# Layer 3 of a graph network: square sums and a negation on VectorE, node sums first in its turn and one group later, exponentials later in ScalarE's turn

## The chip, the cores and the metric

The kernel runs on one core of one Trainium2 chip. The metric is the device time of one execution in microseconds, from the first to the last instruction and what lies around them. The engines are named as in the profile: PE (TensorE), DVE (VectorE), ACT (ScalarE), POOL (GpSimd), SP (SyncE).

## The reference

Four layers on a graph of 12500 nodes with 64 features and 212500 edges (self loops among them), each with a residual: `x = x + layer(relu(layernorm(x)))`. Layer 1 is graph attention (a softmax over each node's edges), layer 2 a weighted sum over edges, layer 3 attention whose logits come from a small network, layer 4 a weighted sum with two projections. Layer 3 is the one that the change touches:

```python
x = concatenate([nodes[snd], nodes[rcv], edg], axis=-1)      # 64 + 64 + 16
q = x @ Wq + bq
h = _layer_norm(relu(x @ W0 + b0), g0, beta0)
h = _layer_norm(relu(h @ W1 + b1), g1, beta1)
logits = relu(h @ Wf + bf)
m = segment_max(logits, rcv);  e = exp(logits - m[rcv])
out = leaky_relu(segment_sum(q * (e / segment_sum(e, rcv)[rcv]), rcv))
```

A layer norm needs the mean square of 64 centred features per edge. That sum of squares is one of the things that the change moves.

## The kernel before

Edges are sorted by node and worked on in steps of 128; four steps make a **group** (`G = 4`), and there are 440 groups (`z.NG`). A tile of a group is 128 partitions by four steps.

Layer 3 has two parts. `mlp_nodes` handles the nodes themselves in 25 groups, fully unrolled. `mlp_edges` handles the edges in 440 groups, by `mlp_pipelined`, which calls `in_turns`. In each **turn** `t`, every engine goes through its own list of stages, in the order in which the list is written; a stage with lag `l` works on group `t - l`. Ten turns (`R2`) are unrolled into one iteration of a hardware loop. Engines are tied together by semaphores alone: `after(eng, sem, value)` waits until a semaphore has counted so many groups. So an engine's order within a turn is fixed by hand, and how the engines stand to each other follows from lags and counts.

The stages of a group, in the order of its data:

- SP loads the group's windows (`load_windows`), POOL gathers rows from a table in memory (`gather`, L1189), two steps at a time, with `guesses` (L1078, the first value of an inverse square root) between the two.
- DVE makes one-hot masks (L1326, L1337), PE turns them (L1254), ACT copies them (L1204, L1205).
- PE adds the receivers' rows by one-hot matmuls (`add_rows`, L1261 and L1263); DVE adds the gathered rows (`add_gathered`, L1365, L1366).
- PE turns the result (L1020), ACT copies it (`mlp_copy0`, L1030), PE multiplies by the first weights (`mlp_first`, L1040). ACT squares and sums: `mlp_square0`, four 128x64 activations with an accumulator each (L1052). DVE makes the variance (`variances`, L1071), POOL the guess, DVE one Newton step in three operations (`newton`, L1084, L1087, L1090), and `mlp_t` scales by it (L1099).
- The same for the second norm: PE turns (`mlp_turn1`, L1110), ACT copies (`mlp_copy1`, L1120), PE multiplies (`mlp_second`, L1129), ACT squares (`mlp_square1`, L1140, L1142), DVE makes the logit (L1151, L1153). One call of `variances`, `guesses` and `newton` serves the first norm of one group and the second norm of an older one.
- Softmax: ACT adds the mask (L1213), PE turns (L1276), DVE takes the maximum (L1330) and carries the peak along (L1349, L1353, L1356). PE brings the peaks to the edges (`peaks_of_edges`, L1283), ACT negates them (`minus_peaks_of_edges`, L1234), ACT takes the exponentials (`exp_logits`, L1222; `exp_peaks`, L1229).
- PE sums over edges (`sums`, L1292), and DVE folds that into the nodes' accumulator in four operations, each waiting for the one before (L1377, semaphore `sum_link`). Their addresses come from `load_blocks`, a load of block numbers into the engine's registers.

Lags before, in the order of each list. ACT: copy0 2, square1 5, mask 6, negation 7, exponentials 7, copy1 4, one-hots 0, square0 2, exp_peaks 7. PE: load_blocks 1, sums 8, add_rows 1, turn1 4, peaks 7, turn one-hots 0, turn logits 6, first 2, turn rows 1, second 4. DVE: one-hots and peaks 0 and 7, variances 3 and 5, load_blocks 8, add_gathered 1, node sums with Newton woven in 8, 3 and 5, mlp_t 3, logit 5.

Layer 1 (`softmax_edges`) has a loop of the same build, with L747 (a reduction), L714 (masks), L726 (node sums), L767 (negation, on DVE) and L629 (exponentials); it is not changed.

Of the kernel before, what the change touches and what calls it, by code (L numbers as in the profile page):

```python
# [1044 lines left out]
def mlp_square0(a, k, dev, g):  # L1045

    s, m = k.s, dev.m0 + g.n
    after(a, s.first_done, m + 1)
    after(a, s.var_done, dev.n0 + g.n - 1)
    hc = k.bank[5 + g.two].rearrange("p (g d) -> p g d", g=G)[:, :, D:2 * D]  # L1050
    for i in range(G):
        last = a.activation(k.sq0[:, i, :], hc[:, i, :], ACT.Square, accum_out=k.ss[:, g.two, 0, i:i + 1])  # L1052
    last.then_inc(s.sq_done[0], 1)


class Deviations:
# [5 lines left out]
    def turn(self, g0, g1):  # L1062
        return self.n0 + (g0.n if g0 else g1.n + 2)

    def variances(self, v, g0, g1):
        k, s = self.k, self.k.s
        if g0:
            after(v, s.sq_done[0], self.m0 + g0.n + 1)
        if g1:
            after(v, s.sq_done[1], self.m0 + g1.n + 1)  # L1070
        v.tensor_scalar(k.var[:], k.ss[:, (g0 or g1).two], 1.0 / D, EPS_MLP, ALU.mult, ALU.add).then_inc(s.var_done, 1)  # L1071
# [8 lines left out]
    def newton(self, v, g0, g1):  # L1080

        k, s, n = self.k, self.k.s, self.turn(g0, g1)
        after(v, s.guess_done, n + 1)
        v.tensor_tensor(k.yy[:], k.guess[:], k.guess[:], ALU.mult).then_inc(s.newton_link, 1)  # L1084
        yield
        after(v, s.newton_link, 3 * n + 1)
        v.scalar_tensor_tensor(k.zz[:], k.yy[:], -0.5, k.var[:], ALU.mult, ALU.mult).then_inc(s.newton_link, 1)  # L1087
        yield
        after(v, s.newton_link, 3 * n + 2)
        v.scalar_tensor_tensor(k.rstd[:], k.zz[:], 1.5, k.guess[:], ALU.add, ALU.mult).then_inc(s.newton_link, 1)  # L1090
        yield


def mlp_t(v, k, dev, g):
    s, m, two = k.s, dev.m0 + g.n, g.two
    after(v, s.first_done, m + 1)
    after(v, s.newton_link, 3 * (dev.n0 + g.n + 1))
# [36 lines left out]
def mlp_square1(a, k, dev, g):  # L1134

    s, m = k.s, dev.m0 + g.n
    after(a, s.second_done, m + 1)
    after(a, s.var_done, dev.n0 + g.n + 1)
    after(a, s.logit_done, m - 1)
    a.activation(k.dots[:, g.two], second_p(k)[:, :, D], ACT.Copy)  # L1140
    for i in range(G):
        last = a.activation(k.sq1[:, i, :], second_p(k)[:, i, 0:D], ACT.Square, accum_out=k.ss[:, g.two, 1, i:i + 1])  # L1142
    last.then_inc(s.sq_done[1], 1)


def mlp_logit(v, k, dev, g, out):

    s, m, two = k.s, dev.m0 + g.n, g.two
    after(v, s.sq_done[1], m + 1)
    after(v, s.newton_link, 3 * (dev.n0 + g.n + 3))  # L1150
# [5 lines left out]
def mlp_edges(nc, z, k):  # L1156
# [7 lines left out]
    me_p = bank[7][:, 3 * P:3 * P + G]  # L1164
    dev = Deviations(k, first, first + 2)
# [4 lines left out]
    with nc.Block() as block:  # L1170
# [13 lines left out]
        def _(pool):  # L1184
            def gather(g, half):
# [8 lines left out]
                ((0,), lambda g: gather(g, 0)), ((3, 5), lambda g0, g1: dev.guesses(pool, g0, g1)),  # L1194
# [3 lines left out]
        def _(a):  # L1198
# [32 lines left out]
            def minus_peaks_of_edges(g):  # L1231
                after(a, s.me_done, g.c + 1)
                after(a, s.ph_done, g.c - 1)
                a.activation(k.nme[:, g.two], me_p, ACT.Copy, scale=-1.0).then_inc(s.nme_done, 1)  # L1234

            mlp_pipelined(a, z, [
                ((2,), lambda g: mlp_copy0(a, k, first + g.n)), ((5,), lambda g: mlp_square1(a, k, dev, g)),
                ((6,), mask_logits), ((7,), minus_peaks_of_edges), ((7,), exp_logits),
                ((4,), lambda g: mlp_copy1(a, k, first + g.n)),
                ((0,), copy_one_hots), ((2,), lambda g: mlp_square0(a, k, dev, g)), ((7,), exp_peaks)])  # L1240

        @block.tensor
        def _(pe):
# [51 lines left out]
            def second(g):  # L1295
                after(pe, s.nme_done, g.c - 2, alone=True)
                mlp_second(pe, k, first + g.n)
# [541 lines left out]
```

## Time and profile before

| | before |
|---|---|
| median of 3 runs | 15458.76 us (15442.37 to 15459.96) |
| the profiled execution's own time | 15454.6 us |
| its span | 15452.5 us |
| mean granted TensorE clock | 0.774 |
| busy: PE / DVE / ACT / POOL | 53% / 60% / 32% / 60% |

The span goes through the layers one after another. The layer 3 node part runs from about 8890 to 9035 us, the edge loop from about 9035 to 12760 us. A view of places gives start, duration, engine, line and operation of single instructions, with the idle time of the engine ahead of them and what ended it; "issue" means that the profile shows nothing that was waited for. Shares over the whole span mix layers with different limits, so the rows that matter are those of the edge loop.

### The profile page before, as it was taken

What the parts mean: (1) busy time and instruction counts of PE and PEld (TensorE: products, weight loads), DVE (VectorE), ACT (ScalarE), POOL (GpSimd) and SP (SyncE); (2) the same over time, 40 slices, a digit from 0 to 9 for tenths busy, and PEclk for the clock granted to TensorE, in tenths of its full rate; (3) what the DMA queues carried; (4) which work ended last, traced back from release to release, by engine and by line L of the source; (5) the groups of instructions that cost most, each with busy time, mean ns of one, the idle gap of its engine ahead of it and who ended that gap; (6) DMA issues with size and microseconds to landing.
All of it is one profiled execution on the core that took longest, in us unless ns stands there. A gap on an engine that the chain in (4) does not pass through costs nothing. (4 is left out here: it accounts for less than half of the span.)

```text
span 15452.5 us, 302331 instructions
## 1 busy us (share of the span) xinstructions
PE 8234.7 (53%) x49436; PEld 7128.8 (46%) x49437; DVE 9293.5 (60%) x36229; ACT 4904.3 (32%) x24016; POOL 9258.2 (60%) x9198
## 2 busy tenths in 40 slices
PE   2000000277777744444447688888888882333334
PEld 1000000277777744444447666667666672333333
DVE  9999998377777773333336745555555555444441
ACT  1022221355555521111110066666666660000001
POOL 0177777766666637777760056666666663777771
PEclk9999999988888865555559889998999995555555
DMA  0000000111111121111113221111111121111112
GB/s 17 11 15 14 15 15 13 23 29 29 29 29 29 29 24 34 34 34 34 34 39 93 77 54 37 37 37 37 37 37 37 37 36 32 27 27 27 27 27 23
DMA packets 1532024, 493.75 MB, mean 32 GB/s; under 512 B 1300270, under 2 KB 1419878, under 8 KB 1531470
## 3 DMA queue, kind: packets, MB, share of 16 engines
q0 software_dynamic: 279040, 306.31, 8.9%
q1 hardware_dynamic: 1252430, 182.60, 7.8%
q14 instruction: 517, 4.24, 0.1%
q8 instruction: 37, 0.61, 0.0%
HBM read 393.00 MB, written 98.20 MB: 32 GB/s over the span
## 5 line engine op out<-in xcount | busy, mean ns | idle before, releaser
L548 POOL DMA_INDIRECT recd_dram<-rec,pos_st x1680 | 1701.3, 1013 | 1209.4 <-ACT pos_st L471 696.2
L595 POOL DMA_INDIRECT rows<-xl_dram,win x1760 | 1676.8, 953 | 989.4 <-DMA win<-recd_dram 510.4
L804 POOL DMA_INDIRECT recs_dram<-rows,place x1760 | 1729.8, 983 | 713.8 <-issue 506.5
L958 POOL DMA_INDIRECT rows<-h_dram,win x1760 | 1671.1, 949 | 724.2 <-issue 534.7
L1189 POOL DMA_INDIRECT rows<-a_dram,win x1760 | 1698.8, 965 | 491.9 <-issue 484.9
L651 PE MATMUL bank<-identb,shared 128*128 128x128 bf16 x1760 | 190.8, 238 | 3015.7 <-DVE shared L729 3012.7
L971 PE MATMUL bank<-rows,ph 128*128 128x64 f32 x3520 | 853.4, 424 | 1533.7 <-DMA rows<-h_dram,win 1533.7
L971 PEld LDWEIGHTS bank<-rows,ph 128*128 128x128 f32 x3520 | 783.5, 327 | 1603.6 <-issue 1603.6
L651 PEld LDWEIGHTS bank<-identb,shared 128*128 128x128 bf16 x1760 | 118.2, 104 | 3039.9 <-issue 3038.9
L1078 POOL TENSOR_TENSOR guess<-var,half 128x8 f32<-128x8 f32 x469 | 779.6, 1662 | 924.8 <-PE bank L1292 511.6
L987 DVE TENSOR_SCALAR ph<-iota,lo,win 128x128 f32<-128x128 f32 x1760 | 499.7, 347 | 896.4 <-PE bank L971 896.3
L380 DVE TENSOR_TENSOR_SCAN acc<-acc,shared 128x168 int32<-128x168 uint8 x1980 | 1012.0, 552 | 0.0
L629 ACT ACTIVATE ph<-eh,nme 128x128 f32<-128x128 f32 x1760 | 562.5, 390 | 1291.1 <-DVE nme L767 1282.7
L852 DVE TENSOR_TENSOR lo<-win,b 128x4 f32<-128x4 f32 x440 | 72.0, 164 | 1495.6 <-DMA win<-recd_dram 1495.6
L830 PE MATMUL bank<-identb,shared 128*128 128x128 bf16 x1760 | 257.5, 300 | 1213.1 <-DVE shared L856 1213.1
L843 PE MATMUL bank<-tab,shared 128*128 x3520 | 863.8, 427 | 56.6 <-DVE rows L865 50.6
L843 PEld LDWEIGHTS bank<-tab,shared 128*128 128x128 f32 x3520 | 783.6, 328 | 167.3 <-issue 167.0
L465 ACT ACTIVATE rec<-attr_in 128x48 f32<-128x48 f32 x560 | 136.7, 244 | 2272.3 <-DMA recd_dram<-rec,pos_st 1756.3
L1365 DVE TENSOR_TENSOR hs<-bank,rows 128x256 f32<-128x256 f32 x440 | 186.8, 425 | 1044.9 <-PE bank L1263 1030.5
L1573 ACT ACTIVATE hs<-shared 128x256 f32 (+1 forms) x25 | 10.4, 416 | 2353.8 <-DMA shared<-h_dram 2292.6
L830 PEld LDWEIGHTS bank<-identb,shared 128*128 128x128 bf16 x1760 | 152.9, 126 | 1283.0 <-issue 1283.0
L1263 PEld LDWEIGHTS bank<-tab,shared 128*128 128x128 f32 x3520 | 599.9, 241 | 288.3 <-issue 288.3
(257 smaller groups left out, 26723.2 us busy)
## 6 DMA issues: line engine op xcount, KB each, us to landing
win<-recd_dram SPq DMA_DIRECT2D x5280, 10.5 KB
shared<-recs_dram SPq DMA_DIRECT2D x520, 134.0 KB, 2.1
rows<-xl_dram,win POOLq DMA_INDIRECT x1760
recs_dram<-rows,place POOLq DMA_INDIRECT x1760
rows<-a_dram,win POOLq DMA_INDIRECT x1760
win<-recs_dram SPq DMA_DIRECT2D x1760, 1.5 KB
rows<-h_dram,win POOLq DMA_INDIRECT x1760
recd_dram<-rec,pos_st POOLq DMA_INDIRECT x1680
```

The source lines that it names most:

```text
L380: v.tensor_tensor_scan(o.run, o.same[:, 0:cc], o.same[:, 0:cc], o.base[:, ds(b, 1)], ALU.add, ALU.bypass).then_inc(s.rank_link[key], 1)
L548: pool.indirect_dma_start(k.recd_dram, bass.IndirectOffsetOnAxis(ap=k.pos_st[:, half, c:c + 1].bitcast(U32), axis=0), k.rec[:, half, c, :] ...
L595: pool.indirect_dma_start(k.rows[:, g.at, i, columns], None, k.xl_dram, bass.IndirectOffsetOnAxis(ap=k.win[:, g.at, i, 0:1].bitcast(U32), ...
L629: last = a.activation(k.ph[:, g.two, i, :], k.eh[:, g.at % 4, i, :], ACT.Exp, bias=k.nme[:, g.two, i:i + 1])
L804: pool.indirect_dma_start(k.recs_dram, bass.IndirectOffsetOnAxis(ap=k.place[:, g.at, i:i + 1].bitcast(U32), axis=0), k.rows[:, g.at, i, 0: ...
L843: last = pe.matmul(z_p(g.two)[:, i, :], k.hotT[:, g.at, i, :], k.tab[:, ds(b, 1), 0:D].rearrange("p a d -> p (a d)"), start=True, stop=True)
L958: pool.indirect_dma_start(k.rows[:, g.at, i, 0:D], None, table, bass.IndirectOffsetOnAxis(ap=k.win[:, g.at, i, 0:1].bitcast(U32), axis=0)) ...
L971: last = pe.matmul(sum_p(g)[:, i, :], weighted[:, g.two, i, :], k.rows[:, g.at, i, 0:D], start=True, stop=True)
L987: last = v.tensor_scalar(weighted[:, g.two, i, :], k.iota[:], k.lo[:, g.two, i:i + 1], k.win[:, g.at, i, 2:3], ALU.is_equal, ALU.mult)
L1078: pool.tensor_tensor(k.guess[:], k.var[:], k.half[:], ALU.pow).then_inc(s.guess_done, 1)
L1189: pool.indirect_dma_start(k.rows[:, g.at, i, 0:2 * D], None, k.a2_dram, bass.IndirectOffsetOnAxis(ap=k.win[:, g.at, i, 0:1].bitcast(U32), ...
L1263: last = pe.matmul(bank[0][:, i * 2 * D:(i + 1) * 2 * D], k.hotT[:, g.at, i, :], k.tab[:, ds(b, 1), :].rearrange("p a d -> p (a d)"), star ...
```

## The change

All in layer 3, in both parts:

- `mlp_square0` and `mlp_square1` square 128x256 in one activation, without accumulators. The sums over 64 features go to DVE: new functions `mlp_sums0` and `mlp_sums1`, one `tensor_reduce` each, with semaphores `ss_done`. `k.ss` has one copy, not two; `k.sq1` has two, not one.
- The negation of the peaks goes from ACT to DVE; `me_p` lies in another bank.
- Newton's three operations are a stage of their own (with `Links`: each waits for the one before), no longer woven into the node sums. The node sums carry `mlp_sums1` and `variances` instead.
- DVE's turn begins with `mlp_sums0`, `load_blocks` and the node sums, whose lag goes from 8 to 10.
- Lags of the softmax go up by one: logit 6, mask 7, turn logits 7, peaks 8, exponentials 8, PE's sums 9. `exp_peaks` and `exp_logits` stand behind `copy1` in ACT's turn, ahead of `square0` and the one-hots.
- PE's order: load_blocks, sums, add_rows, turn1, peaks, first, turn logits, turn rows, turn one-hots, second.

```diff
-def mlp_square0(a, k, dev, g):
-    s, m = k.s, dev.m0 + g.n
+def mlp_square0(a, k, two, m):
+    s = k.s
     after(a, s.first_done, m + 1)
-    after(a, s.var_done, dev.n0 + g.n - 1)
...
-    for i in range(G):
-        last = a.activation(k.sq0[:, i, :], hc[:, i, :], ACT.Square, accum_out=k.ss[:, g.two, 0, i:i + 1])
-    last.then_inc(s.sq_done[0], 1)
+    after(a, s.ss_done[0], m)
...
+    a.activation(k.sq0[:], hc, ACT.Square).then_inc(s.sq_done[0], 1)
+def mlp_sums0(v, k, m):
+    s = k.s
+    after(v, s.sq_done[0], m + 1)
+    v.tensor_reduce(k.ss[:, 0], k.sq0[:], AX, ALU.add).then_inc(s.ss_done[0], 1)
+def mlp_sums1(v, k, two, m):
+    s = k.s
+    after(v, s.sq_done[1], m + 1)
+    v.tensor_reduce(k.ss[:, 1], k.sq1[:, two], AX, ALU.add).then_inc(s.ss_done[1], 1)
...
+        link = Links(v, s.newton_link, 3)
+        link.run(n)
+        link(v.tensor_tensor(k.yy[:], k.guess[:], k.guess[:], ALU.mult))
+        link(v.scalar_tensor_tensor(k.yy[:], k.yy[:], -0.5, k.var[:], ALU.mult, ALU.mult))
+        link(v.scalar_tensor_tensor(k.rstd[:], k.yy[:], 1.5, k.guess[:], ALU.add, ALU.mult))
...
             mlp_pipelined(a, z, [
-                ((2,), lambda g: mlp_copy0(a, k, first + g.n)), ((5,), lambda g: mlp_square1(a, k, dev, g)),
-                ((6,), mask_logits), ((7,), minus_peaks_of_edges), ((7,), exp_logits),
-                ((4,), lambda g: mlp_copy1(a, k, first + g.n)),
-                ((0,), copy_one_hots), ((2,), lambda g: mlp_square0(a, k, dev, g)), ((7,), exp_peaks)])
+                ((2,), lambda g: mlp_copy0(a, k, first + g.n)), ((7,), mask_logits),
+                ((5,), lambda g: mlp_square1(a, k, g.two, first + g.n)), ((4,), lambda g: mlp_copy1(a, k, first + g.n)),
+                ((8,), exp_peaks), ((8,), exp_logits), ((2,), lambda g: mlp_square0(a, k, g.two, first + g.n)),
+                ((0,), copy_one_hots)])
...
             def peaks_of_edges(g):
                 after(pe, s.now_done, g.c + 1, alone=True)
-                after(pe, s.sq_done[1], first + (min(g.n + 3, z.NG) if isinstance(g.n, int) else g.n + 3), alone=True)
+                after(pe, s.nme_done, g.c, alone=True)
...
                 after(pe, s.ph_done, g.c + 1, alone=True)
                 after(pe, s.sum_link, g.c * G, alone=True)
+                after(pe, s.nme_done, g.c + 1, alone=True)
...
             mlp_pipelined(pe, z, [
-                ((1,), load_blocks), ((8,), sums), ((1,), add_rows),
-                ((4,), lambda g: mlp_turn1(pe, k, first + g.n, first + z.NG)), ((7,), peaks_of_edges),
-                ((0,), turn_one_hots), ((6,), turn_logits), ((2,), lambda g: mlp_first(pe, k, g.two, first + g.n)),
-                ((1,), turn_rows), ((4,), second)])
+                ((1,), load_blocks), ((9,), sums), ((1,), add_rows),
+                ((4,), lambda g: mlp_turn1(pe, k, first + g.n, first + z.NG)), ((8,), peaks_of_edges),
+                ((2,), lambda g: mlp_first(pe, k, g.two, first + g.n)), ((7,), turn_logits), ((1,), turn_rows),
+                ((0,), turn_one_hots), ((4,), lambda g: mlp_second(pe, k, first + g.n))])
...
+            def minus_peaks_of_edges(g):
+                after(v, s.me_done, g.c + 1)
+                after(v, s.ph_done, g.c - 1)
+                v.tensor_scalar(k.nme[:, g.two], me_p, -1.0, None, ALU.mult).then_inc(s.nme_done, 1)
 
-            def sums_and_newton(old, g0, g1):
+            def sums_and_squares(old, g0, g1):
+
+                if g0:
+                    mlp_sums0(v, k, first + g0.n)
                 if old:
+                    load_blocks(old)
                     after(v, s.cc_done, old.c + 1)
                     after(v, s.s_done, old.c + 1)
                     nodes = [k.acc[:, ds(b, 1), :].rearrange("p a d -> p (a d)") for b in blocks]
-                steps = dev.newton(v, g0, g1) if g0 or g1 else None
                 for i in range(G):
                     if old:
                         after(v, s.sum_link, old.c * G + i)
                         v.scalar_tensor_tensor(nodes[i + 1], nodes[i], k.cc[:, old.two, i:i + 1], sum_p[:, i, :],
                                                ALU.mult, ALU.add).then_inc(s.sum_link, 1)
-                    if steps and i < 3:
-                        next(steps)
+                    if g1 and i == 0:
+                        mlp_sums1(v, k, g1.two, first + g1.n)
+                    if (g0 or g1) and i == 1:
+                        dev.variances(v, g0, g1)
 
             mlp_pipelined(v, z, [
-                ((0, 7), one_hots_and_peaks), ((3, 5), lambda g0, g1: dev.variances(v, g0, g1)), ((8,), load_blocks),
-                ((1,), add_gathered), ((8, 3, 5), sums_and_newton), ((3,), lambda g: mlp_t(v, k, dev, g)),
-                ((5,), lambda g: mlp_logit(v, k, dev, g, k.e[:, g.at]))])
+                ((10, 3, 6), sums_and_squares), ((0, 8), one_hots_and_peaks), ((1,), add_gathered),
+                ((3, 6), lambda g0, g1: dev.newton(v, g0, g1)), ((8,), minus_peaks_of_edges),
+                ((3,), lambda g: mlp_t(v, k, g.two, first + g.n)),
+                ((6,), lambda g: mlp_logit(v, k, g.two, k.e[:, g.at], first + g.n))])
```

In `mlp_nodes` the same functions are called; there DVE's turn begins with `mlp_sums0`, `mlp_sums1` and `variances`, ahead of L1543, L1550 and L1551, and `newton` stands behind these.

## Rows read from the trace of the kernel before

**Rows 1.** Stretch 10000 to 11000 us: busy PE, PEld, DVE, ACT, POOL; clock, DMA, GB/s.

```profile
10000.00:11000.00 1000.00, 859.72 (x5523) 698.48 (x5522) 548.75 (x2590) 666.47 (x3655) 649.33 (x589) 0.91 0.16 37
```

**Rows 2.** The places of line L1365, once per group: duration min, median, max in ns.

```profile
L1365 DVE TENSOR_TENSOR hs<-bank,rows x440: 423/425/426, 9042.4 to 12755.6; 128x256 f32<-128x256 f32 x147
```

**Rows 3.** Waits, 10000 to 11000 us: us in total, times, longest.

```profile
ACT nme L1234 <- PE bank L1283: 309.4, 117, 4.9
...
PE bank L1020 <- ACT hT L1120: 40.8, 110, 0.4
```

**Rows 4.** Timeline: start, duration, instruction, idle before; one turn and two later starts.

```profile
10002.90 1.08 PE L1292 MATMUL bank<-rows,ph 128*128 128x65 f32 x8 [0.82 <-issue]
...
10005.87 0.42 DVE L1365 TENSOR_TENSOR hs<-bank,rows 128x256 f32<-128x256 f32 x1 [2.02 <-PE bank L1263]
...
10006.22 0.41 DVE L1366 TENSOR_TENSOR rows<-bank,rows 128x256 f32<-128x256 f32 x1
...
10006.55 0.27 DVE L1377 SCALAR_TENSOR_TENSOR acc<-acc,cc,bank 128x65 f32 x1
...
10006.82 0.17 ACT L1234 ACTIVATE nme<-bank 128x4 f32<-128x4 f32 x1 [2.09 <-PE bank L1283]
...
10006.97 0.28 DVE L1377 SCALAR_TENSOR_TENSOR acc<-acc,cc,bank 128x65 f32 x1
...
10007.03 1.28 ACT L1222 ACTIVATE ph<-eh,nme 128x128 f32<-128x128 f32 x4
...
10008.21 0.45 ACT L1120 ACTIVATE hT<-bank,w1b 128x256 f32<-128x256 f32 x1
...
10008.81 0.41 PE L1020 MATMUL bank<-ident,hs 128*128 128x128 f32 x2 [0.37 <-ACT hT L1120]
...
10010.08 0.38 ACT L1030 ACTIVATE hT<-bank 128x256 f32<-128x256 f32 x1
...
10010.65 1.22 PE L1292 MATMUL bank<-rows,ph 128*128 128x65 f32 x8 [0.82 <-issue]
...
10015.29 0.42 DVE L1365 TENSOR_TENSOR hs<-bank,rows 128x256 f32<-128x256 f32 x1 [3.68 <-PE bank L1263]
```

**Rows 5.** One microsecond after that pause: PE busy, clock, DMA share, GB/s.

```profile
10012.00:10013.00 1.00, 1.00 (x2) 0.50 0.18 20
```

**Rows 6.** Groups by line, 9000 to 12500 us: busy, mean ns, idle before.

```profile
L1052 ACT ACTIVATE sq<-bank 128x64 f32<-128x64 f32 x1648 | 334.7, 217 | 17.8 <-PE bank L1040 17.5
L1052 ACT ACTIVATION_READ_ACCUMULATOR sq<-bank 128x1 f32 x1648 | 329.4, 206 | 0.0
```

**Rows 7.** Timeline of layer 1's loop: negation and exponentials, reduction, load, node sum, PE's pauses.

```profile
3500.12 0.38 PE L651 MATMUL bank<-identb,shared 128*128 128x128 bf16 x4 [1.94 <-DVE shared L729]
...
3501.11 0.16 DVE L767 TENSOR_SCALAR nme<-bank 128x4 f32<-128x4 f32 x1
...
3501.30 1.28 ACT L629 ACTIVATE ph<-eh,nme 128x128 f32<-128x128 f32 x4 [2.76 <-DVE nme L767]
...
3502.59 0.42 DVE L747 TENSOR_REDUCE e<-sq 128x4 f32<-128x256 f32 x1
...
3503.44 0.16 DVE L714 TENSOR_TENSOR lo<-win,b 128x4 f32<-128x4 f32 x1 [0.43 <-issue]
3503.87 0.28 DVE L726 SCALAR_TENSOR_TENSOR acc<-acc,cc,bank 128x65 f32 x1 [0.28 <-DVE lo L714]
...
3505.85 0.58 PE L651 MATMUL bank<-identb,shared 128*128 128x128 bf16 x4 [1.65 <-DVE shared L729]
```

**Rows 8.** Timeline of the node part: first of Newton's three operations, and what follows them.

```profile
8954.02 0.17 DVE L1084 TENSOR_TENSOR yy<-guess 128x8 f32<-128x8 f32 x1 [1.87 <-POOL guess L1078]
...
8954.68 0.42 DVE L1099 TENSOR_TENSOR t<-bank,rstd 128x256 f32<-128x256 f32 x1
```

**Rows 9.** Stretch of layer 1's loop: PE busy, granted clock, DMA share, GB/s.

```profile
3500.00:3600.00 100.00, 76.32 (x535) 0.83 0.17 29
```

More of the change, by code:

```diff
@@ L1067, in variances @@
         if g0:
-            after(v, s.sq_done[0], self.m0 + g0.n + 1)
+            after(v, s.ss_done[0], self.m0 + g0.n + 1)
         if g1:
-            after(v, s.sq_done[1], self.m0 + g1.n + 1)
-        v.tensor_scalar(k.var[:], k.ss[:, (g0 or g1).two], 1.0 / D, EPS_MLP, ALU.mult, ALU.add).then_inc(s.var_done, 1)
+            after(v, s.ss_done[1], self.m0 + g1.n + 1)
+        v.tensor_scalar(k.var[:], k.ss[:], 1.0 / D, EPS_MLP, ALU.mult, ALU.add).then_inc(s.var_done, 1)
     def guesses(self, pool, g0, g1):
@@ L1083, in newton, with mlp_t @@
         after(v, s.guess_done, n + 1)
[L1084 to L1095, printed above, removed]
+        link = Links(v, s.newton_link, 3)
[3 more added lines that the diff above has]
+        link(v.scalar_tensor_tensor(k.rstd[:], k.yy[:], 1.5, k.guess[:], ALU.add, ALU.mult))
+        link.end()
+def mlp_t(v, k, two, m):
+    s = k.s
     after(v, s.first_done, m + 1)
-    after(v, s.newton_link, 3 * (dev.n0 + g.n + 1))
     after(v, s.hT_p_done[1], m)
@@ L1131, in mlp_second, with mlp_square1, mlp_logit @@
     last.then_inc(s.second_done, 1)
-def mlp_square1(a, k, dev, g):
-    s, m = k.s, dev.m0 + g.n
+def mlp_square1(a, k, two, m):
+    s = k.s
     after(a, s.second_done, m + 1)
-    after(a, s.var_done, dev.n0 + g.n + 1)
+    after(a, s.ss_done[1], m - 1)
     after(a, s.logit_done, m - 1)
[L1140 to L1148, printed above, removed]
+    a.activation(k.dots[:, two], second_p(k)[:, :, D], ACT.Copy)
+    a.activation(k.sq1[:, two], second_p(k)[:, :, 0:D], ACT.Square).then_inc(s.sq_done[1], 1)
+def mlp_logit(v, k, two, out, m):
+    s = k.s
     after(v, s.sq_done[1], m + 1)
-    after(v, s.newton_link, 3 * (dev.n0 + g.n + 3))
     v.tensor_tensor(k.dot[:], k.dots[:, two], k.rstd[:, 1], ALU.mult).then_inc(s.dot_done, 1)
@@ L1163, in mlp_edges @@
     sum_p = bank[3][:, 0:G * (D + 1)].rearrange("p (g d) -> p g d", g=G)
-    me_p = bank[7][:, 3 * P:3 * P + G]
-    dev = Deviations(k, first, first + 2)
+    me_p = bank[3][:, 3 * P:3 * P + G]
+    dev = Deviations(k, first, first + 3)
     def loaded(g):
@@ L1485, in _ @@
             unrolled(groups, [
-                ((3,), lambda g: mlp_copy0(a, k, g.n)), ((6,), lambda g: mlp_square1(a, k, dev, g)),
+                ((3,), lambda g: mlp_copy0(a, k, g.n)), ((6,), lambda g: mlp_square1(a, k, g.two, g.n)),
                 ((1,), copy_a), ((5,), lambda g: mlp_copy1(a, k, g.n)),
-                ((0,), copy_turned), ((3,), lambda g: mlp_square0(a, k, dev, g))])
+                ((0,), copy_turned), ((3,), lambda g: mlp_square0(a, k, g.two, g.n))])
         @block.sync
@@ L1533, in _ @@
             pool.wait_ge(s.half_set, 1)
-            unrolled(groups, [((4, 6), lambda g0, g1: dev.guesses(pool, g0, g1))])
+            unrolled(groups, [((4, 7), lambda g0, g1: dev.guesses(pool, g0, g1))])
         @block.vector
@@ L1551, in own_rows @@
                 v.tensor_tensor(q_st(g), kept(g)[:, :, D:], a_st(g)[:, :, D:], ALU.add).then_inc(s.zs_done, 1)
-            def newton(g0, g1):
-                for _ in dev.newton(v, g0, g1):
-                    pass
             unrolled(groups, [
-                ((1,), keep_b), ((2,), own_rows), ((4, 6), lambda g0, g1: dev.variances(v, g0, g1)), ((4, 6), newton),
-                ((4,), lambda g: mlp_t(v, k, dev, g)), ((6,), lambda g: mlp_logit(v, k, dev, g, k.eself[:, g.n * G:(g.n + 1) * G]))])
+                ((4,), lambda g: mlp_sums0(v, k, g.n)), ((7,), lambda g: mlp_sums1(v, k, g.two, g.n)),
+                ((4, 7), lambda g0, g1: dev.variances(v, g0, g1)), ((1,), keep_b), ((2,), own_rows),
+                ((4, 7), lambda g0, g1: dev.newton(v, g0, g1)), ((4,), lambda g: mlp_t(v, k, g.two, g.n)),
+                ((7,), lambda g: mlp_logit(v, k, g.two, k.eself[:, g.n * G:(g.n + 1) * G], g.n))])
 def last_nodes(nc, io, z, k):
@@ L1766, in build @@
         k.sq0 = sb("sq0", [P, G, D])
-        k.sq1 = sb("sq1", [P, G, D])
-        k.tmp, k.lr = k.sq0[:].rearrange("p g d -> p (g d)"), k.sq1[:].rearrange("p g d -> p (g d)")
+        k.sq1 = sb("sq1", [P, 2, G, D])
+        k.tmp, k.lr = k.sq1[:, 0].rearrange("p g d -> p (g d)"), k.sq1[:, 1].rearrange("p g d -> p (g d)")
         k.t1 = sb("t1", [P, G, D])
@@ L1771, in build @@
         k.dot = sb("dot", [P, G])
-        k.ss = sb("ss", [P, 2, 2, G])
-        k.var, k.half, k.guess, k.yy, k.zz, k.rstd = [sb(t, [P, 2, G]) for t in ("var", "half", "guess", "yy", "zz", "rstd")]
+        k.ss, k.var, k.half, k.guess, k.yy, k.rstd = [sb(t, [P, 2, G]) for t in ("ss", "var", "half", "guess", "yy", "rstd")]
         k.s = named(
```

15 lines of the change are left out of this document (4 added, 11 removed).

## Prediction

> **What bounds the kernel now.** I read the stretch of the edge loop of layer 3 first (busy time of each engine in one millisecond), then the places of one line that runs once per group, then the waits, then the timeline of one turn. In the millisecond, PE is busy 860 of 1000 us at a mean clock of 0.91, while DVE, ACT and POOL are at 549 to 666 [rows 1]. L1365 runs once per group: 440 times, from 9042.4 to 12755.6 us [rows 2]. So a turn takes (12755.6 - 9042.4) / 439 = 8.46 us, and the loop 440 x 8.46 = 3722 us of the span of 15452.5.
>
> The longest sum of waits is ACT's: nme waits for PE's L1283, 309.4 us in 117 turns [rows 3]. That is idleness, and costs nothing while ACT is ahead. The wait that costs is PE's own: L1020 waits for ACT's L1120 in 110 of 117 turns, 0.37 us each [rows 3]. The timeline of one turn at full clock shows the rest [rows 4]. PE starts its node sums (L1292) at 10002.90 and the next ones at 10010.65: a turn of **7.75 us**. In it PE is idle 0.37 us ahead of L1020 and 0.82 us ahead of L1292, where its queue loads the block numbers; the rest is matmuls. So PE sets the pace, and DVE waits for it (2.02 us ahead of L1365).
>
> What lies between 7.75 and the mean of 8.46 is mostly the clock. After PE's pause at the end of a turn the granted clock can fall to half (0.50, the 1.2 GHz level) [rows 5]. The next L1365 is then at 10015.29, 9.42 us after the one at 10005.87, which is **1.67 us more than at full clock** [rows 4].
>
> **The change, part by part.**
>
> Squares. ACT now does four 128x64 squares with an accumulator read after each: 217 + 206 ns, partly overlapped, twice per group [rows 6]. After, it does one 128x256 each time; the nearest row is ACT's 128x256 read of the same memory, 0.38 us (L1030) [rows 4]. ACT gains at least 2 x 0.4 us a turn, and the 0.17 us of nme [rows 4]. ACT waits 2.09 us ahead of nme anyway, so nothing of that is on the path by itself.
>
> DVE takes two 128x4 from 128x256 reductions. Layer 1 has this very form, L747, 0.42 us [rows 7]. The negation takes 0.16 us (L767) [rows 7]. Together 1.0 us a turn on an engine that is busy 0.55 of the time [rows 1]: with 4.7 us of work in 8.46 it would fit, if it lay beside other work. Newton's three small operations are no longer woven into the node sums. The same three in a row take 8954.68 - 8954.02 = 0.66 us to the next operation [rows 8].
>
> The orders and the lags decide where all this lies. I followed the semaphore counts of the new order. Turn by turn:
>
> - PE's sums (now nine groups behind) wait for sum_link of the group ten behind. DVE does that group in the **same** turn (lag 10). Before, both had lag 8, and PE waited for what DVE had done a turn earlier.
> - DVE's turn begins with mlp_sums0 of the group three behind, and that waits for ACT's square0, which ACT does a turn earlier (lag 2), but now **after** exp_logits.
> - exp_logits waits for nme of the same turn, now an operation of DVE that stands behind add_gathered and Newton; add_gathered waits for PE's add_rows of the same turn; and add_rows stands behind PE's sums.
>
> So the waits close into a ring with exactly one turn in it, and no turn can be shorter than the ring. Its links, at full clock:
>
> 1. PE's sums and add_rows, from L1292 to the start of L1365: 10005.87 - 10002.90 = 2.97 us [rows 4].
> 2. L1365 and L1366 to DVE's next operation: 10006.55 - 10005.87 = 0.68 [rows 4].
> 3. Newton, three in a row: 0.66 [rows 8]. POOL's guess is ready by then, as var now comes early in the turn.
> 4. nme to the first exponential: 3501.30 - 3501.11 = 0.19 [rows 7].
> 5. Four exponentials to ACT's next operation: 10008.21 - 10007.03 = 1.18 [rows 4].
> 6. square0 of 128x256: 0.38 [rows 4], and some 0.07 to wake DVE: 0.45.
> 7. mlp_sums0's start to the first node sum, with load_blocks between them. In layer 1 the reduction L747, the load and L714 lead to the first L726: 3503.87 - 3502.59 = 1.28 [rows 7]. L714 is not there in the new order, so I take 1.2. The bounds are 0.85 (only as far as L714) and 1.4.
> 8. The four node sums. They follow each other every 0.42 us (L1377) [rows 4]. mlp_sums1 (0.42) comes behind the first, which makes that step some 0.62; var comes behind the second. 0.62 + 0.43 + 0.43 + 0.28 = 1.76, and 0.24 for PE's three waits ahead of its sums (PE needs 0.15 from L1120's end at 10008.66 to L1020 [rows 4]). 2.0, between 1.7 and 2.3.
>
> Sum: 2.97 + 0.68 + 0.66 + 0.19 + 1.18 + 0.45 + 1.2 + 2.0 = **9.33 us**, between 8.6 and 10.1 with all bounds at one end. PE's own work in the turn is 7.75 - 0.37 = 7.38 us, its load included, so PE now pauses: some 9.33 - 6.56 = 2.8 us ahead of its sums, its load (0.82) inside the pause. Copy1 is early enough in the new order that the wait of 0.37 us goes away; it saves nothing, since PE is not the bound.
>
> The clock. PE's pause before was 0.82 us plus 0.37 us, and the clock was 0.91. Layer 1 has a coupling of the same kind, and PE idles 1.65 to 1.94 us in one piece in each turn of 6; there the clock is 0.83 at 76% busy [rows 7, 9]. So I expect 0.80 to 0.85 here: 1 - 0.82 = 0.18, or 36% of the time at half clock, 3.5 us of a turn. If that falls on link 1 it costs up to the 1.67 us of the row above; where it falls on PE's later work, the pause absorbs it. I take 0.8 us a turn, bounds 0.2 and 1.6.
>
> The Trainium skill, page "TensorE: Matmul & The Clock Gate", section "Loop structure matters more than you think", says that waits between matmuls let the array go cold. It speaks against this change, which puts a longer pause into each turn, and the row of the fallen clock agrees in kind [rows 5]; the term above goes by the rows alone.
>
> The end of an unrolled iteration of ten turns costs each engine a branch. DVE's stands in its slack now. In the new order little slack is left ahead of mlp_sums0: nme starts 2.97 + 0.68 + 0.66 = 4.31 us into the ring, mlp_t and the two operations of the logit follow it, and link 6 ends at 6.13. I add 0.1 us a turn (0 to 0.3).
>
> The node part of layer 3 changes too. There DVE waits 1.87 us for POOL's guess in each of its 25 turns [rows 8]; with var first that cover improves, but PE is already busy most of that part. Gain 0 to 20 us, taken as 10. The two more turns of lag are mostly empty and cost some 5 us. No DMA is added; the gathers and window loads keep lag 0, but they wait for s_done and negT_done ten groups back, and sums are one group later now, which leaves one turn less of slack for the gathers. At the waits of before there was much more, so I cost it at nothing; without that cover POOL's four gathers of 0.95 us would join the ring.
>
> **The sum.** 9.33 + 0.8 + 0.1 = 10.23 us; x 440 = 4501 us, against 3722: +779. With -10 and +5: +774. On the profiled execution's own 15454.6 us that gives 16229; the median of the runs is 4 us above it: **16230 us**, 5.0% slower.
>
> **Rivals.**
>
> *The load of the block numbers runs ahead.* DVE could fetch them while mlp_sums0 still waits, which takes 0.8 us out of link 7. Then the turn is 8.53 + 0.6 + 0.1 = 9.23 us, 4061 us, +339 - 5: some 15790 us. Against it: in layer 1, L714 starts 0.43 us after L747 has ended, with only "issue" as its reason, though nothing it needs is late [rows 7]. So the load begins once the reduction has begun. The Trainium skill, page "TensorE: Matmul & The Clock Gate", table at its head, gives VectorE a queue of 8 in strict order, by which a front end could work ahead; the row shows that a register load gains little by it. Chance 0.12.
>
> *PE stays the bound, and the turn gets faster.* If the ring were shorter than 7.4 us, all that is left is the wait of 0.37 us that goes: 440 x 0.37 = 163 us, and a few pauses fewer: 15290 us, down to 15200. The place is PE's L1020, the price 0.37, and it decides once the ring is below 7.38 us, that is, if one link is met a turn earlier than I count or if links 7 and 8 together take 1.2 us, not 3.2. For it: PE is 86% busy now and only its own waits cost. Against it: each link has its row, and the lags leave no turn between. Chance 0.06.
>
> *It cancels.* The ring comes out near 8.4 with the clock nearly full. Chance 0.03: it needs all low bounds at once.
>
> *The clock costs more.* PE's pause lets the clock fall in nearly every turn just as sums and add_rows start: 9.33 + 1.6 + 0.3 = 11.2 us, +1215, some 16670 us. Chance 0.12.
>
> **How the numbers follow.** The forecast (turn 9.7 to 10.8 us, 16000 to 16480) has 0.67. The range takes in the first rival and most of the last: 15770 to 16650; left out are the faster case, the cancelling one and the far end of the last. Faster by over 0.2% (31 us, about what a measurement of this kernel can tell from no change): 0.06; within it 0.02; slower 0.92.
>
> **What would show it.** Right: L1365 every 10 us or so; PE idle over 2 us ahead of L1292 with a node sum (the new L1377) as its releaser; DVE idle ahead of mlp_sums0's reduction with ACT's square0 as releaser; the wait of L1020 for L1120 gone; clock 0.80 to 0.85 in the loop; the other layers unchanged. Wrong: PE's matmuls close together with turns of 7.4 us (second rival), or a first node sum less than 0.6 us after mlp_sums0 (first rival), or a turn of which another link, the gathers say, is the last.

## The result and the profile after

| | before | after |
|---|---|---|
| median of 3 runs | 15458.76 us | 16665.09 us (16648.68 to 16682.16) |
| ratio | | 1.0777, 95% interval 1.0762 to 1.0792 |
| span of the profiled execution | 15452.5 us | 16646.7 us |

The change makes the kernel 7.8% slower. The forecast was 5.0% slower, with a range that ended at 16650 us: the time lies 15 us above it. One execution of the kernel before, beside the last experiments, took 28922 us at a granted clock of 0.307 and is left out of every comparison.

First the same views as before. The stretch of one millisecond of the edge loop (busy PE, PEld, DVE, ACT, POOL; clock, DMA share, GB/s), and the places of the line that runs once per group, now L1360:

```profile
10000.00:11000.00 1000.00, 799.38 (x4175) 680.07 (x4173) 499.33 (x2217) 411.11 (x1421) 490.19 (x444) 0.74 0.13 28
```

```profile
L1360 DVE TENSOR_TENSOR hs<-bank,rows x440: 424/425/426, 9049.3 to 13932.3; 128x256 f32<-128x256 f32 x147
```

A turn now takes (13932.3 - 9049.3) / 439 = 11.12 us, against 8.46 [rows 2]. Times 440 that is 4894 against 3722 us: 1172 of the 1194 us that the span has grown. All four engines are busy for a smaller part of the time than before [rows 1], and the clock went from 0.91 to 0.74. The waits of the same millisecond that matter for the argument (total, times, longest):

```profile
PE bank L1291 <- DVE acc L1380: 199.4, 88, 4.8
...
DVE ss L1056 <- ACT sq L1050: 84.8, 81, 1.4
ACT ph L1225 <- DVE nme L1366: 82.2, 89, 1.6
...
DVE nme L1366 <- PE bank L1281: 27.2, 41, 1.1
...
ACT sq L1050 <- PE bank L1040: 11.1, 29, 0.4
```

PE waits for DVE, DVE for ACT and ACT for DVE in nearly every turn, as the ring has it. PE waits 2.3 us a turn for DVE's node sums (L1380); in the same millisecond of the kernel before it waited only for copy1 (L1120) and for its own load. The wait for copy1 is gone, as foreseen.

The timeline of one turn at full clock shows all links (start, duration, instruction, idle before):

```profile
10283.07 1.08 PE L1291 MATMUL bank<-rows,ph 128*128 128x65 f32 x8 [1.29 <-DVE acc L1380]
...
10284.89 1.06 PE L1261 MATMUL bank<-tab,shared 128*128 x8
...
10286.04 0.42 DVE L1360 TENSOR_TENSOR hs<-bank,rows 128x256 f32<-128x256 f32 x1 [0.75 <-issue]
...
10287.31 0.16 DVE L1366 TENSOR_SCALAR nme<-bank 128x4 f32<-128x4 f32 x1
...
10287.51 1.28 ACT L1225 ACTIVATE ph<-eh,nme 128x128 f32<-128x128 f32 x4 [0.74 <-DVE nme L1366]
...
10288.69 0.36 ACT L1050 ACTIVATE sq<-bank 128x256 f32<-128x256 f32 x1
...
10289.09 0.42 DVE L1056 TENSOR_REDUCE ss<-sq 128x4 f32<-128x256 f32 x1 [0.92 <-ACT sq L1050]
...
10290.16 0.28 DVE L1380 SCALAR_TENSOR_TENSOR acc<-acc,cc,bank 128x65 f32 x1 [0.65 <-issue]
...
10291.10 0.71 DVE L1380 SCALAR_TENSOR_TENSOR acc<-acc,cc,bank 128x65 f32 x2
...
10292.07 1.08 PE L1291 MATMUL bank<-rows,ph 128*128 128x65 f32 x8 [2.70 <-DVE acc L1380]
```

From one L1291 to the next it is 10292.07 - 10283.07 = **9.00 us**. L1360 starts 0.09 us after the end of PE's add_rows (L1261), although its row puts the wait down to "issue". And a slow turn, further on in the loop, of which the granted clock of single microseconds tells the cause (PE busy, clock, DMA share, GB/s):

```profile
11012.91 1.94 PE L1291 MATMUL bank<-rows,ph 128*128 128x65 f32 x8 [4.68 <-DVE acc L1380]
...
11018.50 0.42 DVE L1360 TENSOR_TENSOR hs<-bank,rows 128x256 f32<-128x256 f32 x1 [3.87 <-PE bank L1261]
```

```profile
11010.00:11011.00 1.00, 0.00 (x0) 1.00 0.17 24
...
11012.00:11013.00 1.00, 0.09 (x1) 0.50 0.00 0
```

Early in PE's pause the clock is still whole; when the sums start it is at half, and it stays there through PE's sums and add_rows (0.50 until 11018). This first link takes 11018.50 - 11012.91 = 5.59 us instead of 2.97.

The starts of these instructions, subtracted from each other for every turn of the middle of the loop, give the links one by one, in us:

| link | forecast | at full clock | mean of all turns |
|---|---|---|---|
| 1: PE's sums to L1360 | 2.97 | 2.98 | 4.56 |
| 2, 3: add_gathered, Newton, to nme | 1.34 | 1.26 | 1.56 |
| 4: nme to exponentials | 0.19 | 0.20 | 0.20 |
| 5: exponentials to square0 | 1.18 | 1.18 | 1.34 |
| 6: square0 to mlp_sums0 | 0.45 | 0.39 | 0.58 |
| 7, 8: mlp_sums0 to PE's sums | 3.2 | 2.97 | 3.00 |
| turn | 9.33 | 8.98 | 11.24 |

The ring is what the forecast said, 0.35 us shorter. What it had too small stands in the last column: 1.58 us more in link 1, 0.30 where nme waits for PE's L1281, 0.16 where square0 waits for PE's L1040. All three go with PE at half clock: in the 105 of 420 turns without half clock in it, link 1 takes 2.98 us, and in the 110 turns that have half clock all through it, 5.56. Links 2 and 3 take 1.31 and link 5 takes 1.18 us in those 105 turns, 1.64 and 1.39 in the others. The waits for L1281 and L1040 are the last two rows of the list above.

### The profile page after: what moved, and what is told of

Same layout as the page of the kernel before. It is cut to its first block and busy times, and to the rows that moved or that the text cites. A ratio compares the mean times of both kernels' runs of the same rounds, so it can differ in the third digit from the quotient of the medians.

```text
span 16646.7 us, 296552 instructions
## 1 busy us (share of the span) xinstructions
PE 8933.9 (54%) x49436; PEld 7849.0 (47%) x49437; DVE 9745.6 (59%) x37607; ACT 4428.7 (27%) x17066; POOL 9257.9 (56%) x9200
## 5 line engine op out<-in xcount | busy, mean ns | idle before, releaser
L548 POOL DMA_INDIRECT recd_dram<-rec,pos_st x1680 | 1701.1, 1013 | 1210.4 <-ACT pos_st L471 697.5
L651 PEld LDWEIGHTS bank<-identb,shared 128*128 128x128 bf16 x1760 | 120.0, 105 | 3049.4 <-issue 3048.0
L971 PEld LDWEIGHTS bank<-rows,ph 128*128 128x128 f32 x3520 | 783.5, 328 | 1603.4 <-issue 1603.4
L1291 PE MATMUL bank<-rows,ph 128*128 128x65 f32 x3520 | 627.4, 336 | 1003.3 <-DVE acc L1380 1001.1
L1291 PEld LDWEIGHTS bank<-rows,ph 128*128 128x128 f32 x3520 | 566.9, 244 | 1077.4 <-issue 1077.4
L1261 PEld LDWEIGHTS bank<-tab,shared 128*128 128x128 f32 x3520 | 750.3, 295 | 382.0 <-issue 382.0
L1360 DVE TENSOR_TENSOR hs<-bank,rows 128x256 f32<-128x256 f32 x440 | 186.9, 425 | 1249.7 <-issue 1071.0
L843 PEld LDWEIGHTS bank<-tab,shared 128*128 128x128 f32 x3520 | 783.9, 328 | 139.2 <-issue 138.6
L1126 ACT ACTIVATE hT<-bank,w1b 128x256 f32<-128x256 f32 x465 | 220.5, 474 | 2173.3 <-PE bank L1116 2173.2
```

The source lines that it names most:

```text
L548: pool.indirect_dma_start(k.recd_dram, bass.IndirectOffsetOnAxis(ap=k.pos_st[:, half, c:c + 1].bitcast(U32), axis=0), k.rec[:, half, c, :] ...
L843: last = pe.matmul(z_p(g.two)[:, i, :], k.hotT[:, g.at, i, :], k.tab[:, ds(b, 1), 0:D].rearrange("p a d -> p (a d)"), start=True, stop=True)
L971: last = pe.matmul(sum_p(g)[:, i, :], weighted[:, g.two, i, :], k.rows[:, g.at, i, 0:D], start=True, stop=True)
L1261: last = pe.matmul(bank[0][:, i * 2 * D:(i + 1) * 2 * D], k.hotT[:, g.at, i, :], k.tab[:, ds(b, 1), :].rearrange("p a d -> p (a d)"), star ...
```

## The experiments

Where a turn "at full clock" is given, it is the median of the distances between two starts of the once-per-group line with no half clock between them. A "mean turn" is the distance from its first to its last start, over 439. Where no interval is given, a time is that of one execution; the other executions of the kernel before, beside these runs, took 15453 to 15483 us on several chips.

### The load of block numbers out of the ring

```diff
+                if old:
+                    load_blocks(old)
                 if g0:
                     mlp_sums0(v, k, first + g0.n)
                 if old:
-                    load_blocks(old)
```

> The changed kernel with one edit: in DVE's turn the load of the block numbers stands ahead of mlp_sums0 instead of behind it. Theory (a ring of waits with one turn in it, of which the load is a link of about 0.7 us): DVE then loads while it would wait for ACT's square0, the first node sum starts some 0.5 us after mlp_sums0 instead of 1.2, the shortest turns fall from 9.0 to about 8.3 us, and the time from 16650 to about 16330 us (16200 to 16450). Rival (the turn is long because of DVE's added work, or because of PE's half clock alone): the load was not on the path, the time stays at 16650, within 60 us.

Measured: 16155.67 us, mean turn 9.99 us, 8.25 us at full clock. The load was in the ring: 0.74 us shorter at full clock (the theory said 9.0 to 8.3). The whole gain, 1.13 us a turn, is larger than the link that was taken out. PE's pause is shorter too, and the share of the loop at half clock fell with it from 0.50 to 0.44. So **here a shorter ring pays twice**; my expectation missed that, and the time lies 44 us below its range.

### Square0 ahead of the exponentials

```diff
-                ((8,), exp_peaks), ((8,), exp_logits), ((2,), lambda g: mlp_square0(a, k, g.two, first + g.n)),
+                ((2,), lambda g: mlp_square0(a, k, g.two, first + g.n)), ((8,), exp_peaks), ((8,), exp_logits),
```

> The changed kernel with one edit: in ACT's turn square0 stands ahead of exp_peaks and exp_logits. Theory (ring): the four exponentials (1.18 us) and the negation leave the ring, but square0 then waits for PE's mlp_first, some 4.8 us after PE's sums at full clock, so the ring becomes 4.85 + 0.45 + 3.2 = 8.5 us instead of 9.0; where PE is at half clock mlp_first comes later and nothing is gained. Shortest turns 8.4 to 8.6 us, time 16400 us (16200 to 16600). Rival (DVE's added work is the cost): 16650, within 60 us.

Measured: 16405.81 us, as the theory of the ring had it; 8.29 us at full clock (8.4 to 8.6 were foreseen), mean 10.58. The new link shows in the waits, PE's mlp_first ahead of square0, nearly two microseconds in each turn:

```profile
ACT sq L1050 <- PE bank L1040: 183.2, 93, 2.9
```

Taking the exponentials out of the ring lets in more of PE's stages, up to mlp_first, and PE's stages take longer when the clock is at half. At full clock this edit saves as much as the first, but on the whole only half of it.

### The node sums at the end of DVE's turn

```diff
-                ((10, 3, 6), sums_and_squares), ((0, 8), one_hots_and_peaks), ((1,), add_gathered),
+                ((3, 6), squares), ((0, 8), one_hots_and_peaks), ((1,), add_gathered),
...
-                ((6,), lambda g: mlp_logit(v, k, g.two, k.e[:, g.at], first + g.n))])
+                ((6,), lambda g: mlp_logit(v, k, g.two, k.e[:, g.at], first + g.n)), ((9,), node_sums)])
```

> The changed kernel with one part undone: DVE's node sums (and their load of block numbers) stand at the end of its turn at lag 9, so PE's sums wait for what DVE did a turn earlier; both square sums and the variance stand alone at the head of the turn. The square sums and the negation stay on DVE. Theory (ring): the ring is open, PE sets the pace again with 7.4 to 8.0 us at full clock and shorter pauses, so the granted clock in the loop comes back to about 0.9; mean turn 8.0 to 8.8 us, time 15450 us (15200 to 15650). Rival (square sums and negation on DVE are what costs): most of the loss stays, over 16200 us.

Measured: 15651.73 us; mean turn 8.82, 7.77 at full clock, clock 0.83 in the millisecond. Of the 1206 us that the change costs, the place and the lag of the node sums hold 1013 (with them, mlp_sums1 and the variance leave their place between the node sums), while the squares and the negation stay on DVE. The rival is out. But the theory was too hopeful: the time lies just above its range, the clock is 0.83 and not 0.9, and PE still waits for DVE:

```profile
PE bank L1291 <- DVE acc L1384: 114.1, 77, 1.8
DVE acc L1384 <- issue: 102.3, 112, 1.2
```

The ring is not open. By the order of the stages it lacks only exponentials, square0 and mlp_sums0, and it now goes through DVE's turn from add_gathered to the node sums, with the load of block numbers ahead of them ("issue").

### Matmuls that fill PE's pause

```diff
+            def filler(g):
+                after(pe, s.z_kept, g.n, alone=True)
+                for _ in range(3):
+                    pe.matmul(bank[0][:, 0:4 * D], k.ident[:], k.w1c[:].rearrange("p a d -> p (a d)"), start=True, stop=True)
...
-                ((1,), load_blocks), ((9,), sums), ((1,), add_rows),
+                ((1,), load_blocks), ((1,), filler), ((9,), sums), ((1,), add_rows),
```

> The changed kernel with three more matmuls of 256 columns per turn (about 1.3 us at full clock) in PE's pause ahead of its node sums, into a bank that is written anew right after; their result is not used. Theory (the term that I had too small is the clock: PE's pause lets it fall in most turns, and PE's stages at half clock then lengthen the ring): with the pause cut to about half the granted clock in the loop rises from 0.75 to over 0.9, the mean turn falls from 11.1 to about 9.6 us, time about 15990 us (15800 to 16250), though PE does more. Rival (the half clock is only a companion of the pause, the ring's links on DVE and ACT are longer than the row of 9.0 us shows): the time stays or grows, 16600 to 17000 us.

Measured: 16098.08 us, 567 us **less with more work**. Full-clock turns are 8.99 us as in the changed kernel, to the hundredth, so the ring itself is untouched. What changed is the clock, 0.89 against 0.74:

```profile
10000.00:11000.00 1000.00, 868.83 (x5310) 741.00 (x5311) 565.77 (x2510) 457.96 (x1600) 557.00 (x503) 0.89 0.14 31
```

The mean turn fell from 11.12 to 9.85 us. At least 1.27 us a turn of the changed kernel is therefore the price of the clock, and that with a clock that is still not whole. The prediction had 0.8 for all of it.

### The square sums alone

The kernel before, with both squares as one activation each and both reductions on DVE, right ahead of its variance; lags and orders as before.

```diff
-    for i in range(G):
-        last = a.activation(k.sq0[:, i, :], hc[:, i, :], ACT.Square, accum_out=k.ss[:, g.two, 0, i:i + 1])
-    last.then_inc(s.sq_done[0], 1)
+    a.activation(k.sq0[:], hc, ACT.Square).then_inc(s.sq_done[0], 1)
```

> The kernel before with the square sums alone moved: one 128x256 square on ACT each, two reductions on DVE in front of its variance; all orders and lags as before. Theory (the loss is the ring of orders and lags, not the added work of DVE): PE still sets the pace; DVE's reductions, some 0.8 us a turn, lie in its wait for PE's add_rows (2.0 us). Full-clock turn 7.8 us as before, time within 1% of before, 15350 to 15600 us. Rival (the work on DVE costs): over 15800 us.

Measured: 15474.75 us, beside 15475.42 for the kernel before on the same chip. Moving 0.8 us a turn of square sums to DVE costs nothing there, as DVE waits longer than that for PE. The negation was moved alone in no run.

### The node sums first, alone

The kernel before with the node sums first in DVE's turn, at lag 9, and Newton in a row.

```diff
-                ((0, 7), one_hots_and_peaks), ((3, 5), lambda g0, g1: dev.variances(v, g0, g1)), ((8,), load_blocks),
-                ((1,), add_gathered), ((8, 3, 5), sums_and_newton), ((3,)
+                ((9,), node_sums), ((0, 7), one_hots_and_peaks), ((3, 5), lambda g0, g1: dev.variances(v, g0, g1)),
+                ((1,), add_gathered), ((3, 5), newton), ((3,)
```

> The kernel before with the node sums alone moved: load_blocks and the four node sums stand first in DVE's turn at lag 9 (PE's sums keep lag 8, so they wait for DVE in the same turn), Newton's three steps in a row after add_gathered. Squares, negation and ACT's order as before. Theory: this alone closes a ring: PE's sums and add_rows 2.97, add_gathered 0.68, Newton 0.66, mlp_t and logit 0.8, load 1.2, four node sums 1.6, back to PE 0.25: 8.1 us at full clock instead of 7.8, with PE pausing 1.5 us in one piece, so the clock falls more often: granted clock in the loop 0.82 to 0.87, mean turn 9.0 to 9.5 us, time 15700 to 15950 us. Rival (the ring needs ACT's exponentials and square0 in it to matter): 15480, within 100 us.

Measured: 15613.71 us, 138 us slower than the kernel before on the same chip (15475.42). The theory's 15700 to 15950 is missed, and so is the rival's. PE does wait for DVE in nearly every turn:

```profile
PE bank L1292 <- DVE acc L1382: 126.9, 112, 3.9
```

Yet full-clock turns are 7.78 us, no longer than before: I had put this ring at 8.1. The trace has this ring, but shorter: L1292 at 10007.07, L1365 at 10010.05, the first node sum at 10012.90 and the next L1292 at 10014.84, 7.77 us in all. The stretch from L1365 to the first node sum takes 2.85 us, where the expectation had 3.34. That is no longer than PE's own 7.75 us. The loss sits elsewhere. Nine of ten turns take 8.2 to 8.4 us on average in both kernels; the one in which the hardware loop goes round takes 13.24 instead of 10.12 us. DVE idles some 3 us there, and with the node sums first, PE waits behind that. The same thing shows in the changed kernel, whose tenth turn takes 13.88 us against 10.9 of the others, with DVE idle ahead of mlp_sums0 for no reason but "issue":

```profile
11009.80 0.42 DVE L1056 TENSOR_REDUCE ss<-sq 128x4 f32<-128x256 f32 x1 [2.76 <-issue]
```

### PE's load of block numbers hidden

If PE sets the pace of the kernel before, its idle 0.82 us ahead of the sums should be worth 0.8 us a turn. The order of the matmuls stays; only the turn begins earlier in it, with the load.

```diff
-                ((1,), load_blocks), ((8,), sums), ((1,), add_rows),
+                ((1,), load_blocks), ((2,), turn_rows), ((5,), second), ((8,), sums), ((1,), add_rows),
...
-                ((0,), turn_one_hots), ((6,), turn_logits), ((2,), lambda g: mlp_first(pe, k, g.two, first + g.n)),
-                ((1,), turn_rows), ((4,), second)])
+                ((0,), turn_one_hots), ((6,), turn_logits), ((2,), lambda g: mlp_first(pe, k, g.two, first + g.n))])
```

> The kernel before with PE's order turned within itself: its turn begins with load_blocks, then turn_rows and second of the older group (lags 2 and 5), so the load of block numbers (1.0 us of PE's queue) runs while mlp_first's matmuls are still under way. Theory (PE sets the pace of the kernel before, its idle 0.82 us ahead of the sums is this load): full-clock turn 7.0 us instead of 7.78, the only pause left is the wait for copy1, the clock hardly falls; time 15050 us (14950 to 15200). Rival (another wait takes the load's place): 15400 to 15500.

> The kernel of e7_pe_load again, timed in three rounds beside the kernel before, for an interval: as the one look gave 14789 us against 15475, a ratio of 0.956 (0.953 to 0.959).

Measured: 14789.17 us in one execution; 14781.09 us as the median of four more, a ratio to the kernel before of **0.956, 95% interval 0.9544 to 0.9576**. It is faster than both kernels, and than the theory and its rival had it. The millisecond and the places of the once-per-group line:

```profile
10000.00:11000.00 1000.00, 926.00 (x6783) 770.16 (x6782) 679.93 (x3174) 816.81 (x4481) 799.45 (x722) 0.99 0.20 45
```

```profile
L1364 DVE TENSOR_TENSOR hs<-bank,rows x440: 423/424/426, 9058.6 to 12087.5; 128x256 f32<-128x256 f32 x147
```

(12087.5 - 9058.6) / 439 = 6.90 us a turn; 6.70 at full clock, as over 400 of the 439 turns are now. Of the 1.56 us gained per turn, 1.08 are at full clock (0.78 were foreseen). The sums now start 0.52 us after the start of second (L1129), where it was 10010.65 - 10009.15 = 1.50 us before, so that the idle 0.82 us was not all that the load cost. The rest of the gain goes with the clock, 0.99: with the longer of PE's two pauses gone, it hardly ever falls. The wait for copy1, 0.37 us, is the one that is left.

### And copy1 early

```diff
-                ((6,), mask_logits), ((7,), minus_peaks_of_edges), ((7,), exp_logits),
-                ((4,), lambda g: mlp_copy1(a, k, first + g.n)),
+                ((6,), mask_logits), ((4,), lambda g: mlp_copy1(a, k, first + g.n)),
+                ((7,), minus_peaks_of_edges), ((7,), exp_logits),
```

> As e7_pe_load, and ACT takes copy1 ahead of the negation and the exponentials. Theory: PE's wait of 0.37 us for copy1 goes too, the full-clock turn is 6.6 to 6.7 us with no pause, the granted clock in the loop near 1.0; time 14900 us (14800 to 15050). Rival (ACT or DVE then ends last: ACT has 5.7 us of work in a turn): the same time as e7_pe_load within 50 us.

Measured: 14794.83 us, the rival's time. Full-clock turns are 6.48 us, so the edit does shorten them, but the mean turn stays at 6.92: DVE waits longer for POOL's guess (127.0 us in the millisecond, against 85.6 without this edit), the clock is down to 0.97, and the turn that ends an iteration is longer (10.1 against 9.5 us). No run separates these.

### PE's load hidden in the changed kernel

The same edit of PE's order, made in the changed kernel.

> The changed kernel with the edit of e7_pe_load: PE's turn begins with load_blocks, then turn_rows, turn_one_hots and second of the older group, so its load of block numbers is hidden. Theory (in the changed kernel the ring sets the pace and PE's load lies inside its pause): the edit that took 686 us off the kernel before is worth nothing here, 16650 us within 80 us. Rival (PE's own time in the turn is still on the path): 16250 to 16400 us.

Measured: 16637.56 us, against 16665. **The edit that takes 686 us off the kernel before takes 28 off the changed one**, less than the 34 us between its own three executions: there PE's load lies inside its pause. This is the plainest proof that PE's load and order no longer set the pace.

### The squares on DVE in the fast kernel, without and with copy1 early

> e7_pe_load with the square sums on DVE as in e5_squares_alone. In e7_pe_load DVE waits for POOL's guess before Newton (85.6 us in 1000, 133 turns), and the guess for the variance, which waits for ACT's eight small squares; copy1 comes as late as before. Theory: the variance comes 0.4 us earlier, so DVE's wait for the guess goes, but PE still waits 0.37 us for copy1 in the ring peaks, negation, exponentials, copy1, turn_rows, second, sums, add_rows: the full-clock turn stays near 6.7 us, time 14790 us (14700 to 14850). Rival (the guess ends last in e7_pe_load): 14600 to 14700 us.

> e8_pe_load_copy1 (PE's load hidden, copy1 early) with the square sums on DVE. In e8_pe_load_copy1 the full-clock turn was 6.5 us, but DVE waited for POOL's guess in 141 of 144 turns. Theory (there the guess, behind ACT's small squares, had become the bound): with both gone the full-clock turn falls to 6.2 to 6.4 us and time to 14650 us (14550 to 14750). Rival (ACT's squares were not what held the guess, or the clock falls in a new pause): 14790 us as e7 and e8, within 50 us.

Measured: 14998.91 and 14994.96 us (the latter the median of four, 0.9694 of before, interval 0.9677 to 0.9712). Both theories and both rivals missed: it became 200 to 210 us slower than with the squares on ACT. Full-clock turns are 6.96 us in both, whatever copy1 does, so the wait for copy1 is not what ends last. Without copy1 early, DVE idles 0.66 us of "issue" ahead of L1371, in 104 of 134 turns, and a third of a microsecond for the guess. The variance comes later in DVE's turn, 6.10 us after the once-per-group line at full clock, against 5.61 with the squares on ACT; the expectation had it earlier:

```profile
DVE hs L1371 <- issue: 68.9, 104, 0.9
...
DVE yy L1093 <- POOL guess L1087: 45.6, 126, 0.6
```

DVE is 0.73 busy there, and its load of block numbers is no longer under cover. That DVE sets the pace is my reading of these rows; no run took it apart. The same move of work that is free in the kernel before costs some 210 us when PE is faster.

## Why the prediction was right and wrong

**Right: the mechanism.** The waits close into a ring of one turn, in the order and with the links that the forecast lists. Links 1 to 6 hold within 0.1 us. The two edits that take a link out of it, the one that moves the node sums, and the control with PE's load each go the way a ring demands. The same way of counting missed once, where the node sums alone were put first: 8.1 us foreseen, 7.78 measured. What PE waits for, the place of DVE's wait, the vanished wait for copy1, and that the square sums are not the cost, came out as written.

**Right: DVE's front end does not run ahead.** The first rival would have had a turn of 8.5 us; it takes 8.98, and putting the load ahead by hand gives 8.25. From L1056 to the first L1380 it is 10290.16 - 10289.09 = 1.07 us (forecast 1.2).

**Wrong: the term of the clock.** It was taken as 0.8 us a turn, with 1.6 as its bound, worked out from 36% of the time at half clock and a single dip of 1.67 us. This is the step that failed. The clock in the loop is 0.75, not 0.82, so half of the time is at half clock: layer 1, from which I took the figure, pauses 1.65 to 1.94 us in one piece [rows 7], and here the pause is 2.3 us on average; that this is why the clock is lower was not tested by itself. And the bound was none. The dip of before covered only part of sums and add_rows; now the half clock can cover the whole link (5.59 us, 2.6 more than at full clock), and behind it PE's peaks and mlp_first come late enough to hold up nme and square0, which the sum left out. At full clock neither is in the ring. Measured, the term is some 1.9 us a turn (10.9 us in the turns that don't end an iteration, less 8.98): 1.1 us more than forecast, or 480 us.

**Wrong, and smaller: the end of an iteration.** The 0.1 us that I added to the ring was the growth of this cost, not the cost. The kernel before pays it in its 8.46 us, and a ring built from one turn must add the whole: (13.88 + 11.15 - 2 x 10.9) / 10 = 0.32 us a turn. 0.22 us are missing, 97 us in all.

**The ring was 0.35 us too long**, 150 us the other way: mostly links 7 and 8 (2.97 us together, not 3.2). Its range was also stated too wide: the bounds of links 7 and 8 give 8.68 to 9.83 us, not 8.6 to 10.1.

Together: 480 + 97 - 150 = 427 us, against 4894 - 4501 = 393 us by which the loop is longer than forecast; the first turns of the loop, which are short, account for most of the difference.

**Wrong, outside the loop.** The forecast had 5 us less there, and the span shows over 20 us more. From the last once-per-group line to PE's last sums it is 13988.6 - 13932.3 = 56.3 us, against 12794.1 - 12755.6 = 38.5 before: the turns that drain the loop cost 18 us more, not 5. And the loop starts 7 us later, not 10 us earlier.

The rival "the clock costs more" (16670 us) was the case that happened. It had a chance of 0.12, and the range stopped just short of it. That its figure lies only 5 us from the measured one is in part luck: its ring was 0.35 us too long, and its clock term, 1.6, some 0.3 too small.

The node part of layer 3 is too small to matter: its L1556 runs from 8903.6 to 9014.7 us, 111.1 us, against 9011.2 - 8896.9 = 114.3 for the same line before.

## What to carry to other kernels

Before moving a stage in a hand-ordered loop, write down for each wait whether it is met in the same turn or a turn earlier; if the same-turn waits close into a circle, its links add up, whatever the busy shares say. When a ring makes TensorE pause, price the pause with every TensorE stage at half clock, and again with the stages that would then be last. Where TensorE sets the pace, look for idle time marked "issue" ahead of it: a register load in its queue can be moved under running matmuls, and here that was worth 4.4%.

## What the runs showed of the hardware

- **The clock follows short pauses.** Two idle stretches of 0.82 and 0.37 us in a turn of 7.75 us go with a clock of 0.91, and no pause of PE in that loop, from 9100 to 12700 us, is longer than 1.56 us. The longer stretch gone, the clock is 0.99; with a pause of 2.3 us on average it is 0.74; with matmuls without use in that pause it is 0.89 and the kernel is faster. The Trainium skill, page "TensorE: Matmul & The Clock Gate", section "Why this matters for your kernels", asks only that long idle gaps between bursts of matmuls be avoided, and every pause in the loop of the kernel before is shorter than the gap that it names. The trace does not agree: there the clock was at half for 18% of the loop even so.
- **DVE idles 2.76 us where the hardware loop goes round**, with nothing waited for. The turn that holds it is about 3 us longer than the others in the changed kernel (13.88 against 10.9 us), where it lies in a ring. In the kernel before, where DVE has slack, that turn is longer as well, by 1.8 us (10.12 against 8.32); which engine costs it there was not taken apart.
- **A load of block numbers stops an engine's queue.** It shows as idle time of "issue": 0.82 us ahead of PE's sums, 0.65 us ahead of DVE's node sums. The page of the profile counts it as no engine's work.
